# Warm sums that write over their own decays in PSUM, and full step sizes made ahead of a chunk's last two sums

## The chip, the cores and the metric

The kernel runs on all eight cores of one Trainium2 chip. Each core computes one half of the rows of one batch element, and the cores don't exchange anything. The metric is the device time of the slowest core in microseconds.

## What is computed

Everything is float32. For each of 4 batch elements, 128 rows come from a state space kernel and 512 rows from text; the 640 rows of width 1024 then go through a selective-scan mixer and a gated low-rank layer. What the change touches is the mixer's scan, here in the reference, cut down:

```python
proj = hidden_states @ W_in.T
u, gate = jnp.split(proj, 2, axis=-1)
...                                   # causal conv of 4 taps, silu, projections to dt, B, C
delta = jax.nn.softplus(dt @ Wdt.T + dt_bias)          # step sizes, [rows, 2048]

def step(state, xs):
    d_t, B_t, C_t, u_t = xs
    dA = jnp.exp(d_t[..., None] * A)                    # A: [2048, 16]
    state = dA * state + (d_t * u_t)[..., None] * B_t[:, None, :]
    y_t = jnp.einsum('bdn,bn->bd', state, C_t)
    return (state, y_t)
...
y = jnp.swapaxes(ys, 0, 1) + u * D_param
y = y * jax.nn.silu(gate)
return y @ W_out.T
```

## The kernel before, in words

The 2048 channels are 16 chunks (DC) of 128, which lie on the partitions; each has 16 states (N). A core holds 640 slots of rows (TOK): 320 "warm" slots (WARM), of which it needs only the state that they leave behind, and 320 "full" slots (FULL), which it puts out. For the warm slots no scan over time is made: the state at their end is one sum over 320 slots of drive times the decay from that slot to the end. For the full slots the recurrence runs as a scan along time.

The program has three parts: a front part (state space kernel, normalisation, projections, convolution), the scan part `scan_part`, and an output part. Everything that follows is in the scan part. States are taken in pairs (PAIR = 2), so a chunk is 8 pairs (PAIRS), and there are 128 pairs g in all, k = 2g being the number of the first state. Each engine runs its own list in order, and semaphores tie them together:

- **TensorE** makes the step sizes of a chunk before softplus, in two products of 320 columns: `step_product` (L1012) with FULL_SLOTS, into the bank `dt_ps`, and with WARM_SLOTS, into the same bank once ScalarE has copied the first out. The bank is shared with the gate's product (`gate_product`, L1019, eight pieces laid between the sums 2 to 9). For each state it adds a product to the bank `y_ps` (L1084: identity times `prod`); ahead of the first of a chunk it starts that bank with u times D (L1082). At fixed steps it also puts in pieces of the final projection (`unit_product`, L1043).
- **ScalarE** copies the step sizes out of PSUM (`step_x`, L791 for full, L794 for warm), takes their softplus in three parts (`step_size`), and makes the decays of each pair (`decays`): those of the second warm sum into the bank `second_warm` (L837), those of the first into the end of the pair's own two banks `place` (L843), then those of the scans of the pair's two states (L844, L846) with a zero ahead of each (L845). It runs one pair ahead of VectorE. It also takes the gate's sigmoid (L813, L816, L819, two parts behind pair 5 and one behind pair 6) and copies finished pieces of the projection out (L860).
- **GpSimd** makes `du`, step size times u (L903), once per chunk, and then `drive` (L918), du times B, one instruction per pair, in a ring of three (RING_U).
- **VectorE** takes for each pair: the scan (L951, in place over `place`, both states in one instruction of 642 elements); the two warm sums of the next pair (L945), each of 320 elements with its sum going to the element of `drive` at which that state's scan starts (`first_state`); and the product with C (L959) into a ring of two (RING_C), one half of which lies in the tile `s4T`. Once per chunk there come, behind scan 5 of the chunk (SPANS_AT), the sum that ends the step sizes of the next chunk and the scan that makes its distances to the end (`spans`, L928 and L932); behind product 6 (GATE_AT) the gate (L964); and behind the first product of the next chunk the finish (L970), which multiplies the chunk's result with its gate.

A warm sum is one `scalar_tensor_tensor` with an accumulator output; the profile shows it as two rows, the instruction and a DVE_READ_ACCUMULATOR. Its elementwise result isn't used by anybody. Before, both sums write it to one scratch row of 320 elements at the end of the SBUF tile `w_place` (`junk`), and each waits until the one ahead of it has ended: `need(dve, warm_ok, k)`.

Of the kernel before, what the change touches and what calls it, by code (L numbers as in the profile page):

```python
# [29 lines left out]
WARM = TOK // 2  # L30
FULL = TOK - WARM
D = 2048
DC = D // P
N = 16
# [29 lines left out]
FULL_SLOTS, WARM_SLOTS = "full", "warm"  # L64
# [13 lines left out]
W_PLACE = RING_W * KC * P + TXT_TILES * L + DC * RBC  # L78


def need(eng, sem, count):

    if count > 0:
        eng.wait_ge(sem, count)
# [543 lines left out]
def scan_part(nc, a, sem, keep):  # L628
# [4 lines left out]
    with ExitStack() as ctx:  # L633
# [8 lines left out]
        PAIR, SEG = 2, FULL + 1  # L642
# [12 lines left out]
        w_g, w_dt = sb("w_g_sb", [P, 2, KC, P]), keep["w_dt"]  # L655

        s4_room = s4T[:].rearrange("p k t -> p (k t)")
        g_sig, junk = s4_room[:, 0:FULL], keep["w_place"][:, W_PLACE - WARM:]

        own_prod = sb("prod", [P, PAIR * FULL])  # L660
        prod = [t.rearrange("p (m t) -> p m t", m=PAIR) for t in (s4_room[:, FULL:FULL + PAIR * FULL], own_prod[:])]
# [4 lines left out]
        warm_drive = lambda k: drive[:, (k // PAIR) % RING_U, SEG * (k % PAIR) + 1:SEG * (k % PAIR) + SEG]  # L666
# [256 lines left out]
        def _(dve):  # L923
# [11 lines left out]
            def warm(g):  # L935

                for m, decay in enumerate((first_warm(g), second_warm)):
                    k = PAIR * g + m
                    if m == 0:
                        dve.wait_ge(decay_ok, DECAYS * g + 2)  # L940
                    else:
                        dve.wait_ge(second_ok, g + 1)
                    dve.wait_ge(drive_ok, k + 1)
                    need(dve, warm_ok, k)
                    dve.scalar_tensor_tensor(out=junk, in0=decay, scalar=1.0, in1=warm_drive(k),  # L945
                                             op0=ALU.mult, op1=ALU.mult, accum_out=first_state(k)).then_inc(warm_ok, 1)

            def scan(g):
# [36 lines left out]
            dve.wait_ge(b_mm, 3)  # L985
            dve.tensor_copy(by_half(b_bc[:, 2, :]), spread_banks[2][:, :, 0:WARM]).then_inc(b_dve, 1)
            warm(0)
            for c in range(DC):
                for n in range(0, N, PAIR):
# [13 lines left out]
        @block.tensor  # L1003
        def _(pe):
            def step_product(half, c):
                if half == FULL_SLOTS:
                    need(pe, wdt_ld[c % 2], DMA * (c // 2))
                    need(pe, g_used, c - 1)
                    need(pe, dl_cp, 2 * c)
                elif c:  # L1010
                    pe.wait_ge(dl_cp, 2 * c + 1)
                pe.matmul(dt_ps if half == FULL_SLOTS else warm_dt(c), w_dt[:, c % 2, :], ssmT[0:R, WARM:] if half == FULL_SLOTS else ssmT[0:R, 0:WARM],  # L1012
                          start=True, stop=True).then_inc(dl_mm, 1)

            def gate_product(m, c):
                if m == 0:
                    pe.wait_ge(wg_ld[c % 2], DMA * (c // 2 + 1))
                    pe.wait_ge(dl_cp, 2 * min(c + 2, DC))
                mm = pe.matmul(g_ps, w_g[:, c % 2, m, :], xnT[:, m, WARM - HS:WARM - HS + FULL], start=(m == 0), stop=(m == KC - 1))  # L1019
                if m == KC - 1:  # L1020
                    mm.then_inc(g_mm, 1)

            def unit_product(k):
                j, c = unit_step[k]
                g, x, i = units[j]
                if c is None:


                    pe.wait_ge(unit_cp, j + (j > len(units) - 3))
                    pe.matmul(two(unit_ps[:]), ident[:], partial(j % len(O_UNITS)), start=True, stop=False)  # L1030
                    return
                halves = (0, 1) if x is None else (x,)
                if c == GROUPS[g][0]:
                    for half in halves:
                        pe.wait_ge(wo_ld[half], DMA * (g + 1))
                    if g == 0:
                        need(pe, unit_cp, j)
                        pe.wait_ge(dl_cp, 2)
                pe.wait_ge(y_ok, c + 1)
                n = O_SIZES[i]  # L1040
                for half in halves:
                    to = slice(n * half, n * half + n) if x is None else slice(0, n)
                    mm = pe.matmul(unit_ps[to], u_all[:, c, WARM + P * i:WARM + P * i + n], w_out[half][:, c - GROUPS[g][0], :],  # L1043
                                   start=(g == 0 and c == GROUPS[g][0]), stop=(c == GROUPS[g][-1]))
                if c == GROUPS[g][-1]:
                    mm.then_inc(unit_mm, 1)

            def spread(n):


                if n == 2:
                    pe.wait_ge(b_act, 1)
                elif n == 3:
                    pe.wait_ge(dl_cp, 2)
                elif n > 3:
                    pe.wait_ge(b_act, n - 1)
                for x in range(2):
                    last = pe.matmul(spread_banks[n][:, x, 0:WARM], ident[0:RBC, R + n:R + n + 1].broadcast_to([RBC, P]),
                                     ssmT[:, WARM * x:WARM * x + WARM], start=True, stop=True)
                last.then_inc(b_mm, 1)  # L1060

            step_product(FULL_SLOTS, 0)
            step_product(WARM_SLOTS, 0)
            for n in range(SPREAD):
                spread(n)
                if n == 3:
                    step_product(FULL_SLOTS, 1)
            pe.wait_ge(b_act, SPREAD - 1)
            for c in range(DC):
                for n in range(N):  # L1070
                    k = N * c + n
                    if n == 0 and c + 1 < DC:
                        step_product(WARM_SLOTS, c + 1)
                    if 2 <= n < 2 + KC:
                        gate_product(n - 2, c)
                    if k in unit_step:
                        unit_product(k)
                    if n == 0:

                        need(pe, y_ok, c)  # L1080
                        pe.wait_ge(diag_ok, c + 1)
                        pe.matmul(y_ps, d_diag[:, c % 2], u_all[:, c, WARM:], start=True, stop=False)  # L1082
                    pe.wait_ge(prod_ok, k // PAIR + 1)
                    pe.matmul(y_ps, ident[:], prod[(k // PAIR) % RING_C][:, k % PAIR], start=False, stop=(n == N - 1)).then_inc(sum_ok, 1)  # L1084
                    if n == N - 1 and c + 2 < DC:
                        step_product(FULL_SLOTS, c + 2)


def output_part(nc, a, sem, keep):
# [399 lines left out]
```

## Time and profile before

| what | value |
|---|---|
| median of 3 runs | 737.93 us (737.0 to 742.09) |
| profiled execution | 735.89 us |
| its span on the slowest core, core 3 | 734.1 us |
| spans of the eight cores | 724.1 to 734.1 us |
| VectorE busy | 618.1 us (84% of the span) |
| TensorE busy | 620.5 us (85%) |
| GpSimd busy | 426.8 us (58%) |
| ScalarE busy | 414.1 us (56%) |

The span runs from the first to the last instruction of a core; the time of the execution has about 2 us more around it. The shares are means over all three parts of the program. In rows of the trace the first number is the start in microseconds from the start of the span and the second the duration; "x4" means that four rows stand in one; what ended the idle time ahead of an instruction stands in brackets. Matmul durations are modelled and overlap each other. A float32 matmul shows as two rows. Line numbers are those of the kernel before.

### The profile page before, as it was taken

Reading aid. Unit: us, or ns where it says so; the run is one execution under the profiler, and the core shown is the slowest. Engines: PE = TensorE matmul, PEld = TensorE weight load, DVE = VectorE, ACT = ScalarE, POOL = GpSimd, SP = SyncE. Lnnn points to the kernel's source line nnn. Section 1 sums busy time; section 2 is a strip of 40 time slices with the busy share of each in tenths; the row PEclk is TensorE's granted clock in tenths of the full one; section 3 lists DMA queues with packets and bytes.
Section 4 is the critical chain, followed back from the end, with each engine's and each line's share of the span. In section 5 each row is a group of like instructions: output and inputs, shape, how many; then the busy total and the mean of one; then the engine's idle time right before and its main releaser. Section 6 shows DMA issues by size and latency. Waiting matters only on the chain. (4 is left out here: it accounts for less than half of the span.)

```text
span 734.1 us, 8004 instructions; the slowest of 8 cores (724.1 to 734.1 us)
## 1 busy us (share of the span) xinstructions
PE 620.5 (85%) x2248; PEld 339.8 (46%) x2248; DVE 618.1 (84%) x1179; ACT 414.1 (56%) x956; POOL 426.8 (58%) x170
## 2 busy tenths in 40 slices
PE   3999998999785786877988888868888979789997
PEld 2744443588542443434544344534445434434442
DVE  5999999378589999999999999999999999967321
ACT  2740114223575877767768778877877878632000
POOL 1170000000289889889898999998999998913000
PEclk9999999999976858858799999999999999998878
DMA  8212332363390060000000020100102000028001
GB/s 253 85 67 87 87 94 79 115 195 121 107 277 32 33 228 31 10 21 32 0 31 32 0 89 29 59 30 30 60 29 90 1 29 0 1 63 242 0 29 43
DMA packets 19409, 52.14 MB, mean 71 GB/s; under 512 B 4938, under 2 KB 6362, under 8 KB 18852
## 3 DMA queue, kind: packets, MB, share of 16 engines
q1 hardware_dynamic: 18644, 49.04, 21.4%
q10 hardware_dynamic: 720, 2.58, 1.2%
q8 instruction: 18, 0.29, 0.2%
q14 instruction: 27, 0.22, 0.1%
HBM read 49.73 MB, written 1.88 MB: 70 GB/s over the span
## 5 line engine op out<-in xcount | busy, mean ns | idle before, releaser
L918 POOL TENSOR_TENSOR drive<-du,raw_bc 128x1280 f32<-128x1280 f32 (+1 forms) x131 | 370.6, 2844 | 179.2 <-DVE du L931 146.1
L951 DVE TENSOR_TENSOR_SCAN place<-place,drive 128x642 f32<-128x642 f32 x128 | 191.1, 1493 | 0.1
L1084 PE MATMUL y_unit_ps<-prod,ident 128*128 128x320 f32 x256 | 103.3, 505 | 55.5 <-DVE prod L959 55.4
L565 PE MATMUL u_ps<-xnT,w_place 128*128 128x512 f32 (+1 forms) x304 | 113.7, 535 | 3.4 <-ACT raw_bc L248 2.6
L1084 PE MATMUL y_unit_ps<-s4T,ident 128*128 128x320 f32 x256 | 101.8, 500 | 16.3 <-DVE s4T L959 16.2
L837 ACT ACTIVATE second_warm<-span,a_par 128x320 f32<-128x320 f32 x128 | 68.1, 532 | 68.8 <-DVE w_place L945 67.6
L1084 PEld LDWEIGHTS y_unit_ps<-prod,ident 128*128 128x128 f32 x256 | 49.4, 209 | 108.8 <-DVE prod L959 85.0
L1019 PE MATMUL dt_ps<-xnT,w_g_sb 128*128 128x320 f32 x256 | 91.0, 437 | 0.0
L1084 PEld LDWEIGHTS y_unit_ps<-s4T,ident 128*128 128x128 f32 x256 | 52.3, 216 | 65.9 <-DVE s4T L959 39.3
L565 PEld LDWEIGHTS u_ps<-xnT,w_place 128*128 128x128 f32 x304 | 54.0, 198 | 60.2 <-issue 55.7
L945 DVE SCALAR_TENSOR_TENSOR w_place<-second_warm,drive 128x320 f32<-128x320 f32 x128 | 63.0, 492 | 18.2 <-POOL drive L918 1.4
L843 ACT ACTIVATE place<-span,a_par 128x320 f32<-128x320 f32 x128 | 68.0, 531 | 15.7 <-DVE s4T L959 0.4
L1043 PE MATMUL y_unit_ps<-w_place,u_all 128*128 128x512 f32 (+1 forms) x156 | 69.5, 616 | 0.1
L945 DVE SCALAR_TENSOR_TENSOR w_place<-place,drive 128x320 f32<-128x320 f32 x128 | 60.7, 474 | 8.5 <-ACT place L844 8.5
L846 ACT ACTIVATE place<-span,a_par 128x320 f32<-128x320 f32 x128 | 67.0, 523 | 0.0
L844 ACT ACTIVATE place<-span,a_par 128x320 f32<-128x320 f32 x128 | 65.8, 514 | 0.0
L1019 PEld LDWEIGHTS dt_ps<-xnT,w_g_sb 128*128 128x128 f32 x256 | 49.6, 194 | 21.2 <-issue 1.6
L959 DVE TENSOR_TENSOR prod<-place,c_bc 128x640 f32<-128x640 f32 x64 | 52.5, 820 | 0.0
L959 DVE TENSOR_TENSOR s4T<-place,c_bc 128x640 f32<-128x640 f32 x64 | 52.5, 820 | 0.0
L524 DVE SCALAR_TENSOR_TENSOR u_all<-raw_bc,conv_w,u_all 128x378 f32<-128x378 f32 (+1 forms) x96 | 45.7, 545 | 0.0
L248 ACT COPY raw_bc<-u_ps 128x512 f32<-128x512 f32 x16 | 9.4, 592 | 58.5 <-PE u_ps L565 58.5
L1012 PE MATMUL dt_ps<-ssmT,w_dt 64*128 64x320 f32 x62 | 31.7, 599 | 11.1 <-ACT span L791 10.0
(230 smaller groups left out, 755.0 us busy)
## 6 DMA issues: line engine op xcount, KB each, us to landing
w_place<-in_w_u SPq DMA_DIRECT2D x32, 512.0 KB, 3.5
w_g_sb<-in_w_g SPq DMA_DIRECT2D x16, 512.0 KB, 3.5
w_place<-in_w_out SPq DMA_DIRECT2D x4, 1024.0 KB, 5.1
w_place<-in_w_out SPq DMA_DIRECT2D x2, 1280.0 KB, 12.9
w_place<-in_rows ACTq DMA_DIRECT2D x4, 512.0 KB, 7.8
w_a_sb<-in_w_a SPq DMA_DIRECT2D x1, 2048.0 KB, 11.5
w_b_sb<-in_w_b SPq DMA_DIRECT2D x1, 2048.0 KB, 16.9
raw_bc<-bc_scr SPq DMA_DIRECT2D x3, 640.0 KB, 12.0
```

What stands on the lines that cost most here:

```text
L565: last = pe.matmul(out, w_u[:, j % RING_W, m, :], columns[:, m, :], start=(m == 0), stop=(m == KC - 1))
L837: act.activation(second_warm, span[:, c % 2, rest], ACT.Exp, scale=a_par[:, k + 1:k + 2]).then_inc(second_ok, 1)
L843: act.activation(first_warm(g), span[:, c % 2, rest], ACT.Exp, scale=a_par[:, k:k + 1]).then_inc(decay_ok, 1)
L844: act.activation(by_state(g)[:, 1, 1:], span[:, c % 2, step], ACT.Exp, scale=a_par[:, k + 1:k + 2]).then_inc(decay_ok, 1)
L846: act.activation(by_state(g)[:, 0, 1:], span[:, c % 2, step], ACT.Exp, scale=a_par[:, k:k + 1]).then_inc(decay_ok, 1)
L918: pool.tensor_tensor(rows_of(g)[:, n % PAIR:n % PAIR + many, :, 1:], by_half(du[:, c % 2]).unsqueeze(1).broadcast_to([P, many, 2, FULL]), ...
L945: dve.scalar_tensor_tensor(out=junk, in0=decay, scalar=1.0, in1=warm_drive(k), op0=ALU.mult, op1=ALU.mult, accum_out=first_state(k)).then_ ...
L951: dve.tensor_tensor_scan(pair_decay(g), pair_decay(g), full_drive(g), 0.0, ALU.mult, ALU.add).then_inc(scan_ok, 1)
L959: dve.tensor_tensor(prod[g % RING_C], by_state(g)[:, :, 1:], c_bc[:, k % N:k % N + PAIR], ALU.mult).then_inc(prod_ok, 1)
L1019: mm = pe.matmul(g_ps, w_g[:, c % 2, m, :], xnT[:, m, WARM - HS:WARM - HS + FULL], start=(m == 0), stop=(m == KC - 1))
L1043: mm = pe.matmul(unit_ps[to], u_all[:, c, WARM + P * i:WARM + P * i + n], w_out[half][:, c - GROUPS[g][0], :], start=(g == 0 and c == GROU ...
L1084: pe.matmul(y_ps, ident[:], prod[(k // PAIR) % RING_C][:, k % PAIR], start=False, stop=(n == N - 1)).then_inc(sum_ok, 1)
```

## The change

The scratch row is gone. A warm sum writes its elementwise result over the decays that it reads, in PSUM: the first over its part of `place`, the second over `second_warm`. With no row shared, it no longer waits for the warm sum ahead of it. The wait of the scan for both sums, and of ScalarE's decays for them, stay. And the product of the full step sizes of chunk c + 2 moves in TensorE's list: from behind the last sum of chunk c to ahead of the last two.

```diff
-        g_sig, junk = s4_room[:, 0:FULL], keep["w_place"][:, W_PLACE - WARM:]
+        g_sig = s4_room[:, 0:FULL]
...
                     dve.wait_ge(drive_ok, k + 1)
-                    need(dve, warm_ok, k)
-                    dve.scalar_tensor_tensor(out=junk, in0=decay, scalar=1.0, in1=warm_drive(k),
+                    dve.scalar_tensor_tensor(out=decay, in0=decay, scalar=1.0, in1=warm_drive(k),
                                              op0=ALU.mult, op1=ALU.mult, accum_out=first_state(k)).then_inc(warm_ok, 1)
...
                     if n == 0 and c + 1 < DC:
                         step_product(WARM_SLOTS, c + 1)
+                    if n == N - PAIR and c + 2 < DC:
+                        step_product(FULL_SLOTS, c + 2)
...
                     pe.matmul(y_ps, ident[:], prod[(k // PAIR) % RING_C][:, k % PAIR], start=False, stop=(n == N - 1)).then_inc(sum_ok, 1)
-                    if n == N - 1 and c + 2 < DC:
-                        step_product(FULL_SLOTS, c + 2)
```

TensorE's list at the end of a chunk, before. L1084 are the sums, L1012 the step sizes (full first, then warm), L1082 the start of the next chunk's bank:

```order
 L1084 MATMUL y_unit_ps<-prod,ident 128x320 [waits prod_ok] x2
 L1084 MATMUL y_unit_ps<-s4T,ident 128x320 [waits prod_ok] x2
 L1084 MATMUL y_unit_ps<-prod,ident 128x320 [waits prod_ok] x2
 L1012 MATMUL dt_ps<-ssmT,w_dt 128x320 [waits dl_cp,g_used,wdt_ld0]
 L1012 MATMUL dt_ps<-ssmT,w_dt 128x320 [waits dl_cp]
 L1082 MATMUL y_unit_ps<-u_all,d_diag 128x320 [waits diag_ok,y_ok]
```

The same place after the change, where these are L1085, L1011 and L1083:

```order
 L1085 MATMUL y_unit_ps<-prod,ident 128x320 [waits prod_ok] x2
 L1085 MATMUL y_unit_ps<-s4T,ident 128x320 [waits prod_ok] x2
 L1011 MATMUL dt_ps<-ssmT,w_dt 128x320 [waits dl_cp,g_used,wdt_ld0]
 L1085 MATMUL y_unit_ps<-prod,ident 128x320 [waits prod_ok] x2
 L1011 MATMUL dt_ps<-ssmT,w_dt 128x320 [waits dl_cp]
 L1083 MATMUL y_unit_ps<-u_all,d_diag 128x320 [waits diag_ok,y_ok]
```

The full step sizes, with all three of their waits, have gone ahead of sums 14 and 15; the warm ones stay behind them.

VectorE's list in a pair, before: the two warm sums, the product of the pair ahead, and the scan (which this list, too, calls SCALAR_TENSOR_TENSOR):

```order
 L945 SCALAR_TENSOR_TENSOR w_place,drive<-place,drive 128x320 [waits warm_ok,drive_ok,decay_ok]
 L945 SCALAR_TENSOR_TENSOR w_place,drive<-second_warm,drive 128x320 [waits warm_ok,drive_ok,second_ok]
 L959 TENSOR_TENSOR s4T<-place,c_bc 128x640 [waits sum_ok,scan_ok]
 L951 SCALAR_TENSOR_TENSOR place<-place,drive 128x642 [waits warm_ok,decay_ok]
```

And after:

```order
 L944 SCALAR_TENSOR_TENSOR place,drive<-place,drive 128x320 [waits drive_ok,decay_ok]
 L944 SCALAR_TENSOR_TENSOR second_warm,drive<-second_warm,drive 128x320 [waits drive_ok,second_ok]
 L958 TENSOR_TENSOR s4T<-place,c_bc 128x640 [waits sum_ok,scan_ok]
 L950 SCALAR_TENSOR_TENSOR place<-place,drive 128x642 [waits warm_ok,decay_ok]
```

The order is the same; warm_ok is gone from both warm sums, and their first output is the tile that they read.

## Rows read from the trace of the kernel before

**Rows 1.** Windows, 381 to 632 us: busy us (instructions), then PEclk, DMA, GB/s.

```profile
core 3: us, PE busy (x) PEld busy (x) DVE busy (x) ACT busy (x) POOL busy (x), PEclk, DMA share, GB/s
381.00:632.00 251.00, 209.90 (x640) 109.88 (x640) 240.30 (x469) 195.85 (x457) 227.16 (x82) 0.98 0.10 35
```

**Rows 2.** Timeline, VectorE: finishes of chunks 0, 3, 13 and 14.

```profile
237.08 0.48 DVE L970 TENSOR_TENSOR u_all<-y_unit_ps,s_gate 128x320 f32<-128x320 f32 x1
...
323.33 0.48 DVE L970 TENSOR_TENSOR u_all<-y_unit_ps,s_gate 128x320 f32<-128x320 f32 x1
...
603.90 0.48 DVE L970 TENSOR_TENSOR u_all<-y_unit_ps,s_gate 128x320 f32<-128x320 f32 x1
604.29 1.49 DVE L951 TENSOR_TENSOR_SCAN place<-place,drive 128x642 f32<-128x642 f32 x1
...
631.61 0.48 DVE L970 TENSOR_TENSOR u_all<-y_unit_ps,s_gate 128x320 f32<-128x320 f32 x1
```

**Rows 3.** Timeline, VectorE: one pair, from scan to scan.

```profile
302.35 1.49 DVE L951 TENSOR_TENSOR_SCAN place<-place,drive 128x642 f32<-128x642 f32 x1
303.75 0.47 DVE L945 SCALAR_TENSOR_TENSOR w_place<-place,drive 128x320 f32<-128x320 f32 x1
304.15 0.08 DVE L945 DVE_READ_ACCUMULATOR w_place<-place,drive 128x1 f32 x1
304.36 0.49 DVE L945 SCALAR_TENSOR_TENSOR w_place<-second_warm,drive 128x320 f32<-128x320 f32 x1
304.78 0.08 DVE L945 DVE_READ_ACCUMULATOR w_place<-second_warm,drive 128x1 f32 x1
304.78 0.82 DVE L959 TENSOR_TENSOR prod<-place,c_bc 128x640 f32<-128x640 f32 x1
305.51 1.49 DVE L951 TENSOR_TENSOR_SCAN place<-place,drive 128x642 f32<-128x642 f32 x1
```

**Rows 4.** Groups by line and form, VectorE: busy us, mean ns, idle before.

```profile
L951 DVE TENSOR_TENSOR_SCAN place<-place,drive 128x642 f32<-128x642 f32 x128 | 191.1, 1493 | 0.1
L945 DVE SCALAR_TENSOR_TENSOR w_place<-second_warm,drive 128x320 f32<-128x320 f32 x128 | 63.0, 492 | 18.2 <-POOL drive L918 1.4
L945 DVE SCALAR_TENSOR_TENSOR w_place<-place,drive 128x320 f32<-128x320 f32 x128 | 60.7, 474 | 8.5 <-ACT place L844 8.5
...
L932 DVE TENSOR_TENSOR_SCAN span<-ones,span 128x319 f32<-128x319 f32 x16 | 13.1, 822 | 0.5
```

**Rows 5.** Timeline, TensorE, ScalarE, VectorE: the turn of chunk 3 to 4.

```profile
320.30 2.50 PE L1084 MATMUL y_unit_ps<-prod,ident 128*128 128x320 f32 x4 [1.06 <-DVE prod L959]
322.73 1.43 PE L1012 MATMUL dt_ps<-ssmT,w_dt 64*128 64x320 f32 x2
...
324.19 0.53 ACT L791 ACTIVATE span<-dt_ps,dt_bias 128x320 f32<-128x320 f32 x1 [2.39 <-PE dt_ps L1012]
...
325.52 0.52 ACT L844 ACTIVATE place<-span,a_par 128x320 f32<-128x320 f32 x1
...
326.08 0.49 DVE L945 SCALAR_TENSOR_TENSOR w_place<-place,drive 128x320 f32<-128x320 f32 x1 [0.85 <-ACT place L844]
```

**Rows 6.** Timeline, GpSimd and VectorE around L928, in two chunks.

```profile
218.21 5.75 POOL L918 TENSOR_TENSOR drive<-du,raw_bc 128x1280 f32<-128x1280 f32 x2 [0.66 <-DMA raw_bc<-bc_scr]
224.72 2.11 POOL L903 TENSOR_TENSOR du<-span,u_all 128x640 f32<-128x640 f32 x1 [0.76 <-DVE span L928]
226.97 11.47 POOL L918 TENSOR_TENSOR drive<-du,raw_bc 128x1280 f32<-128x1280 f32 x4
...
221.83 2.81 DVE L928 SCALAR_TENSOR_TENSOR span<-span,sp_tmp 128x640 f32<-128x640 f32 x1
...
420.83 2.91 POOL L918 TENSOR_TENSOR drive<-du,raw_bc 128x1280 f32<-128x1280 f32 x1 [0.25 <-DVE place L951]
...
423.85 0.81 DVE L928 SCALAR_TENSOR_TENSOR span<-span,sp_tmp 128x640 f32<-128x640 f32 x1
...
425.43 0.47 DVE L945 SCALAR_TENSOR_TENSOR w_place<-place,drive 128x320 f32<-128x320 f32 x1
```

## The prediction

> **What bounds the kernel now.** I read the windows by stage first, then the starts of one VectorE instruction that comes once per chunk, then one period of VectorE row by row, and last the other engines around the end of a chunk. All rows are of core 3, the slowest.
>
> In the windows [rows 1] the reader is to see VectorE busy for 240.3 of 251 us between 381 and 632 us, with GpSimd next (227.2) and TensorE and ScalarE behind (209.9, 195.9). The scan part (about 197 to 656 us of the span) is therefore VectorE's. It finishes a chunk with L970, once each: 237.08 is chunk 0, 631.61 is chunk 14 [rows 2], so 14 chunks take 394.53 us. They are of two kinds. 603.90 to 631.61 is 27.71 us; 237.08 to 323.33 is three chunks of 28.75 us. 14 times 27.71 is 387.9, so 6.6 us of the stretch are the excess of the slower kind.
>
> One period of VectorE holds a pair of states [rows 3]: scan at 302.35, first warm sum at 303.75 (1.40 later), second at 304.36 (0.61), product at 304.78 (0.42), next scan at 305.51 (0.73). That is 3.16 to 3.17 us. A chunk has eight pairs (25.3), the gate and the finish at 0.40 each (603.90 to 604.29 is a finish), and the step-size sum and its scan (423.85 to 425.43, 1.58; [rows 6]): 27.7, which is the period of the faster kind. So nothing but VectorE's own instructions bounds those chunks, and each 0.1 us per pair is 0.8 us per chunk.
>
> The two warm sums are the same instruction on the same sizes, yet behind the first stand 0.61 us and behind the second 0.42. Behind the first, its accumulator read runs 304.15 to 304.23 and the engine then idles 0.13 us until the second may start; behind the second, the product starts at the same instant as the accumulator read (304.78). The difference is the wait on warm_ok, which the code has only because both write the same scratch row. By line it is the 18.2 us of idle time ahead of the second sum, of which just 1.4 belong to GpSimd [rows 4].
>
> The slower kind of chunk has one more wait. TensorE ends its last two sums and only then makes the full step sizes (322.73); ScalarE waited 2.39 us for them, from 321.80 to 324.19; so it gave the next decays late (L844 at 325.52), and VectorE stood 0.85 us at 326.08 [rows 5]. The waits of this sort on L844 sum to 8.5 us, 2.6 of which are one at 209 us in the start-up.
>
> **The change, part by part.** I sum against the profiled execution: 735.89 us with a span of 734.1. The median of the three runs is 737.93, so 2.0 us are added at the end.
>
> *The wait between the warm sums goes.* The best that can come of it is that the second sum starts as the product does now, with the accumulator read: 0.61 becomes 0.40 (303.75 to 304.15). It would then also run without an idle engine ahead of it, as the first does, so its 0.42 becomes 0.40 too. That is 0.23 us per pair; the pair falls from 3.17 to 2.94. The least is nothing. In between, if the second sum had to let the accumulator read end (0.08), 0.15 us per pair. I take 0.23, because the product behind the second sum shows the spacing with just such a read between.
>
> The Trainium skill has a rule against this: VectorE: DVE Perf Modes, "The DRAIN you can't avoid", says that the engine's pipeline empties after each instruction anyhow and that a semaphore costs nothing extra. By it this part would bring nothing; by the row of 304.78 it brings 0.19 us and more.
>
> *The elementwise result goes to PSUM, in place.* No warm sum writes PSUM before. The nearest rows are the two scans [rows 4]: 642 elements from and to PSUM in 1493 ns, 319 elements from and to SBUF in 822. Both fit 2.08 ns per element plus 159 ns, so writing PSUM adds no fixed time. What they don't show is a write each cycle. Low end: 0, as for the scan; high end: the scan's pace per element, 320 x 2.08 ns plus 0.07 us of spacing, 0.74 in place of 0.40 for each of 256 sums. I take 0, since the scan's pace is the same in SBUF and so is the scan's own. The first sum writes the half of its tile behind the decays that ScalarE is still filling, and reads it there already, so no new meeting of engines is made.
>
> *Full step sizes ahead of the last two sums.* Nothing is added: the same two passes, moved ahead of two sums. TensorE is idle there, 1.06 us ahead of the last two sums at 320.30, against about 1.2 us that the two passes take in the slower kind of chunk; what it must wait for, g_used, comes from the gate, 0.40 us behind the product that its sums 12 and 13 need. ScalarE's copy then starts where its decays end (321.80), 2.4 us earlier, and next decays are not late. The 0.85 us of the slower chunks go: 6.6 us over 14 chunks. If that cover were gone, the last two sums would come up to 1.2 us later (322.73 to 324.19 less a semaphore), and only the finish waits for those.
>
> *What is late next.* 27.71 less 8 x 0.23 is 25.87 us per chunk for VectorE. GpSimd now comes close. The step-size sum at L928 reads two SBUF tensors, and it can't run beside a drive: at 221.83 it was issued while GpSimd ran two drives until 223.96, and took 2.81 us in place of 0.81, that is from 223.83, 0.13 before GpSimd's recorded end [rows 6]. GpSimd's du waits for that sum (0.89 us from 223.83 to 224.72), takes 2.25 to the first drive (226.97), and four drives take 11.47. One turn is 0.89 + 2.25 + 22.9 - 0.13 = 25.9 us: du can't start before the sum, and the sum not before the last drive ends. Today the last drive ends at 423.74, 0.11 us ahead of the sum at 423.85, so it already just fits. With both loops at 25.9 I take 26.0 us per chunk, that is 1.0 us of the gain (14 x 0.1, less rounding) given back.
>
> The Trainium skill (SBUF — State Buffer, "Who interferes with whom") says that a VectorE instruction with two SBUF inputs and a GpSimd one that reads SBUF exclude each other for the whole of the first; the 2.81 us agree. If they ran side by side, the chunk would be 25.87.
>
> Sum: 14 x (27.71 - 26.0) = 23.9, and 6.6 of ScalarE's wait, 30.5. Before 237 us the first chunk is held by GpSimd's drives and the stalled sum; only the four pairs behind it gain, 0.9. Behind 631.61 six pairs gain 1.4. Together 32.8 us; the parts before 197 and behind 656 us stay. 735.89 - 32.8 = 703.1, and 2.0 more for the median: 705.
>
> **The rivals.**
> A, the accumulator read holds the next sum: 0.15 per pair. Chunk 27.71 - 1.2 = 26.5, gain 16.8 + 6.6 + 1.5 = 24.9, time 713. For it: no row shows a sum with an accumulator directly behind such a read. Against it: the product does start with one.
> B, ScalarE's wait stays, or another takes its place (the gate's sigmoid or the copy of a finished projection, now with 0.23 us less room per pair): 6.6 us less gain, time 712. For it: ScalarE is busy 196 of 251 us and only the pauses in between give way. Against it: 251 less 196 us is 55 us of pauses in nine chunks, 0.76 per pair on the mean, of which 0.23 go; and the 1.58 us of step-size work on VectorE, once a chunk, hide one late batch of decays.
> C, the wait cost nothing of its own and the engine refills anyhow, which is the skill's rule above as a mechanism here: only 6.6 us, time 731. The 0.13 us of idle time against none speak against it.
> D, slower: the in-place write runs at the scan's pace. The pair is 1.40 + 0.74 + 0.74 + 0.74 = 3.62 in place of 3.17; 128 x 0.45 = 58 less 6.6 gives 51 us more, time 789. It decides from 0.54 us per sum: at 0.515 the pair is as long as now, and 6.6 us over 256 sums is 0.025. For it: PSUM is read and written in the same bank each cycle, which no row shows. Against it: the scan's 2.08 ns are the same in SBUF, so they are the scan's.
>
> **How the numbers follow.** Forecast 0.66, A 0.16, B 0.08, C 0.05, D 0.05. The forecast's own range is 701 (both loops at 25.87 and a little) to 711 (26.4 per chunk, waits of ScalarE in some chunks). A, with part of B on top, reaches 722. C and D are left out. A measurement of this kernel tells about 1% from no change, 730.6 us: forecast, A and B are faster, 0.90; C is within, 0.05; D is slower, 0.05.
>
> **What would show it.** The second warm sum starts 0.40 us behind the first, with no idle time; both last 474 ns; pairs are 2.94 apart. L970 comes each 26.0 us in all chunks. ScalarE's wait for the step sizes is gone, and with it VectorE's at L844. L928 takes 0.9 to 1.1 us in most chunks, with GpSimd's last drive ending inside it. Wrong if warm sums last over 500 ns (D), if a gap of 0.08 stays (A), of 0.13 (C), or if idle time ahead of L844 sums to over 5 us (B).

## The result and the profile after

| | before | changed | ratio (95% interval) |
|---|---|---|---|
| median of 4 runs each | 740.01 us | 711.14 us | 0.9619 (0.956 to 0.9677) |
| profiled execution | 735.89 us | 710.7 us | |
| its span, slowest core | 734.1 us (core 3) | 708.9 us (core 4) | |
| spans of the eight cores | 724.1 to 734.1 us | 693.1 to 708.9 us | |
| predicted | | 705.0 us | 701 to 722 |

The kernel is 3.8% faster by the ratio, which leaves out executions in which the cores of one die ran markedly slower at a lower granted clock (one of the changed kernel's four); the medians take them in. The forecast's sum ended at 703.1 us for the profiled execution, and 710.7 came: 7.6 us of the expected 32.8 are missing. The finishes of the chunks are L969 now. Timeline, VectorE, changed kernel, core 4: chunks 0, 5, 6, 8, 9, 14 and 15 (in brackets what the engine waited for).

```profile
234.43 0.47 DVE L969 TENSOR_TENSOR u_all<-y_unit_ps,s_gate 128x320 f32<-128x320 f32 x1
...
366.37 0.48 DVE L969 TENSOR_TENSOR u_all<-y_unit_ps,s_gate 128x320 f32<-128x320 f32 x1
393.48 0.49 DVE L969 TENSOR_TENSOR u_all<-y_unit_ps,s_gate 128x320 f32<-128x320 f32 x1 [0.80 <-PE y_unit_ps L1085]
...
473.98 0.48 DVE L969 TENSOR_TENSOR u_all<-y_unit_ps,s_gate 128x320 f32<-128x320 f32 x1
500.22 0.48 DVE L969 TENSOR_TENSOR u_all<-y_unit_ps,s_gate 128x320 f32<-128x320 f32 x1
...
605.11 0.48 DVE L969 TENSOR_TENSOR u_all<-y_unit_ps,s_gate 128x320 f32<-128x320 f32 x1
628.46 0.49 DVE L969 TENSOR_TENSOR u_all<-y_unit_ps,s_gate 128x320 f32<-128x320 f32 x1 [2.35 <-PE y_unit_ps L1085]
```

From 473.98 to 500.22 a chunk takes 26.24 us; [rows 2] had 27.71. The chunk from 366.37 to 393.48 takes 27.11, and the one behind it 28.05 (to 421.53). Laid beside [rows 2], stretch by stretch, slowest core against slowest core:

| stretch | before | changed | difference | forecast |
|---|---|---|---|---|
| start to first warm sum | 199.46 | 197.60 | -1.86 | 0 |
| to the finish of chunk 0 | 37.62 | 36.83 | -0.79 | -0.9 |
| finish 0 to finish 14 | 394.53 | 370.68 | -23.85 | -30.5 |
| finish 14 to 15 | 23.60 | 23.35 | -0.25 | -1.4 |
| the rest | 78.89 | 80.44 | +1.55 | 0 |

One pair of VectorE, changed kernel, beside [rows 3]:

```profile
477.35 1.49 DVE L950 TENSOR_TENSOR_SCAN place<-place,drive 128x642 f32<-128x642 f32 x1
478.75 0.47 DVE L944 SCALAR_TENSOR_TENSOR place<-place,drive 128x320 f32<-128x320 f32 x1
479.14 0.14 DVE L944 DVE_READ_ACCUMULATOR place<-place,drive 128x1 f32 x1
479.14 0.53 DVE L944 SCALAR_TENSOR_TENSOR second_warm<-second_warm,drive 128x320 f32<-128x320 f32 x1
479.59 0.14 DVE L944 DVE_READ_ACCUMULATOR second_warm<-second_warm,drive 128x1 f32 x1
479.59 0.82 DVE L958 TENSOR_TENSOR s4T<-place,c_bc 128x640 f32<-128x640 f32 x1
480.33 1.49 DVE L950 TENSOR_TENSOR_SCAN place<-place,drive 128x642 f32<-128x642 f32 x1
```

The second sum starts with the accumulator read of the first, 0.39 us behind its start, as forecast. But the read lasts 0.14 us instead of 0.08 and the second sum 0.53 instead of 0.47, so 0.45 us stand behind it and not 0.40. The pair takes 2.98 us; the forecast had 2.94. The groups by line and form (busy us, mean ns, idle ahead) say the same of all 128 pairs, beside [rows 4]:

```profile
L944 DVE SCALAR_TENSOR_TENSOR second_warm<-second_warm,drive 128x320 f32<-128x320 f32 x128 | 67.8, 530 | 1.2 <-POOL drive L918 1.2
L944 DVE SCALAR_TENSOR_TENSOR place<-place,drive 128x320 f32<-128x320 f32 x128 | 60.7, 474 | 3.8 <-ACT place L844 3.8
```

The idle time ahead of the second sum fell from 18.2 to 1.2 us, all GpSimd's; the idle time behind ScalarE's L844 from 8.5 to 3.8, of which 3.5 belong to the start-up (0.78 at 197.60 and 2.69 at 207.35).

### The profile page after: what moved, and what is told of

It is laid out like the page before. It is cut to its first block and busy times, and to the rows that moved or that the text cites. A ratio compares the mean times of both kernels' runs of the same rounds, so it can differ in the third digit from the quotient of the medians.

```text
span 708.9 us, 8004 instructions; the slowest of 8 cores (693.1 to 708.9 us)
## 1 busy us (share of the span) xinstructions
PE 614.3 (87%) x2248; PEld 337.8 (48%) x2248; DVE 612.2 (86%) x1179; ACT 414.8 (59%) x956; POOL 426.1 (60%) x170
## 5 line engine op out<-in xcount | busy, mean ns | idle before, releaser
L1085 PE MATMUL y_unit_ps<-prod,ident 128*128 128x320 f32 x256 | 101.1, 496 | 40.3 <-DVE prod L958 40.2
L1085 PE MATMUL y_unit_ps<-s4T,ident 128*128 128x320 f32 x256 | 99.4, 489 | 16.0 <-DVE s4T L958 16.0
L1085 PEld LDWEIGHTS y_unit_ps<-prod,ident 128*128 128x128 f32 x256 | 49.2, 207 | 91.6 <-DVE prod L958 68.7
L1085 PEld LDWEIGHTS y_unit_ps<-s4T,ident 128*128 128x128 f32 x256 | 51.3, 210 | 62.5 <-DVE s4T L958 36.8
L1042 PE MATMUL y_unit_ps<-w_place,u_all 128*128 128x512 f32 (+1 forms) x156 | 68.8, 617 | 0.6 <-DVE u_all L969 0.6
L944 DVE SCALAR_TENSOR_TENSOR second_warm<-second_warm,drive 128x320 f32<-128x320 f32 x128 | 67.8, 530 | 1.2 <-POOL drive L918 1.2
L844 ACT ACTIVATE place<-span,a_par 128x320 f32<-128x320 f32 x128 | 65.6, 513 | 0.0
L944 DVE SCALAR_TENSOR_TENSOR place<-place,drive 128x320 f32<-128x320 f32 x128 | 60.7, 474 | 3.8 <-ACT place L844 3.8
L903 POOL TENSOR_TENSOR du<-span,u_all 128x640 f32<-128x640 f32 x15 | 31.5, 2103 | 11.4 <-DVE span L928 11.4
```

What stands on the lines that cost most here:

```text
L844: act.activation(by_state(g)[:, 1, 1:], span[:, c % 2, step], ACT.Exp, scale=a_par[:, k + 1:k + 2]).then_inc(decay_ok, 1)
L944: dve.scalar_tensor_tensor(out=decay, in0=decay, scalar=1.0, in1=warm_drive(k), op0=ALU.mult, op1=ALU.mult, accum_out=first_state(k)).then ...
```

## The experiments

Two numbers are read from each kernel: its time, and the *scan part*, which is the time from the first warm sum to the last finish, as the mean over the eight cores of the profiled execution. The second is the better measure of this change, because the time of the slowest core takes in an output part that is 66 to 72 us long on some cores and 76 to 81 on others (below). It falls from 458.6 us before to 428.75 in the changed kernel, by 29.8. On the slowest core it fell by 24.9 alone (455.8 to 430.9), because core 3 was among the quickest there before (cores 455.2 to 462.4) and core 4 the slowest after (426.8 to 430.9). The runs were made on more than one chip; the scan part of the changed kernel is the same within 0.2 us in its three profiles (428.75, 428.6, 428.7), so it can be compared across them.

| kernel | time, us | before on the same chip | ratio (95%) | scan part, us |
|---|---|---|---|---|
| wait_kept | 729.68 | 732.9 | 0.9964 (0.9931 to 0.9997) | 456.35 |
| two_rows | 698.99 | 732.9 | 0.9531 (0.9501 to 0.9562) | 424.1 |
| sums_only | 714.56 | 732.9 | 0.9731 (0.9692 to 0.9769) | 436.6 |
| steps_only | 724.55 | 732.9 | 0.9879 (0.985 to 0.9909) | 449.7 |
| changed_again | 711.24 | 741.25 | 0.9587 (0.9557 to 0.9617) | 428.6 |
| filled | 707.44 | 741.25 | 0.9527 (0.9464 to 0.959) | 428.4 |
| two_rows_filled | 706.29 | 741.25 | 0.9507 (0.9462 to 0.9552) | 424.5 |
| short_du | 707.25 | 741.25 | 0.9516 (0.9477 to 0.9555) | 425.2 |
| changed_third | 710.29 | 743.22 | 0.9565 (0.9543 to 0.9588) | 428.7 |
| two_rows_again | 708.54 | 743.22 | 0.9536 (0.9518 to 0.9553) | 425.0 |
| two_rows_late | 714.66 | 743.22 | 0.9619 (0.9587 to 0.9651) | 430.2 |

changed_again and changed_third are the changed kernel as it is, two_rows_again is two_rows as it is.

### Is it the wait, or the place of the output?

wait_kept is the changed kernel with the wait put back. The first warm sum, the second and the moved step sizes are all as changed, apart from this line.

```diff
+                    need(dve, warm_ok, k)
                     dve.scalar_tensor_tensor(out=decay, in0=decay, scalar=1.0, in1=warm_drive(k),
```

> The changed kernel with the wait of each warm sum for the one ahead put back; the sums still write in place in PSUM. Theory 1 (the gain is the wait): the second sum starts 0.61 us behind the first again, pairs are 3.17 us, every chunk 27.7, and the time is that of the kernel before less only what the early step sizes bring, 0.99 of it, 733 to 736 us. Theory 2 (the wait costs nothing of its own, the engine empties anyhow, and the gain is from elsewhere): pairs stay at 2.98 and the time at 711.

Timeline, VectorE, wait_kept:

```profile
474.12 0.48 DVE L945 SCALAR_TENSOR_TENSOR place<-place,drive 128x320 f32<-128x320 f32 x1
474.51 0.14 DVE L945 DVE_READ_ACCUMULATOR place<-place,drive 128x1 f32 x1
474.79 0.50 DVE L945 SCALAR_TENSOR_TENSOR second_warm<-second_warm,drive 128x320 f32<-128x320 f32 x1
475.20 0.14 DVE L945 DVE_READ_ACCUMULATOR second_warm<-second_warm,drive 128x1 f32 x1
475.20 0.82 DVE L959 TENSOR_TENSOR s4T<-place,c_bc 128x640 f32<-128x640 f32 x1
```

The second sum starts 0.67 us behind the first, which is 0.28 us later than in the changed kernel (0.39), and 17.9 us of idle time stand ahead of the second sums again. The scan part is 27.6 us longer than the changed kernel's. So the wait is what the gain of the warm sums comes from, and the theory that a wait is free falls. The chunk came out at 28.1 us and not at 27.7, and the time at 0.996 of the kernel before and not at 0.99: with the wait, the longer accumulator read is paid in full as well.

two_rows takes the wait away in another manner: each of the two sums has a scratch row of its own in SBUF, and waits only for the sum two ahead. The rest is as changed.

```diff
+        in_two = lambda t: t.rearrange("p (x t) -> p x t", x=2)
+        junks = (in_two(keep["w_place"][:, W_PLACE - WARM:]), xnT[:, 0:2, 0:WARM // 2])
...
-                    dve.scalar_tensor_tensor(out=decay, in0=decay, scalar=1.0, in1=warm_drive(k),
+                    need(dve, warm_ok, k - 1)
+                    dve.scalar_tensor_tensor(out=junks[m], in0=in_two(decay), scalar=1.0, in1=in_two(warm_drive(k)),
```

> The changed kernel, but the warm sums write to SBUF again, the two of a pair to two separate scratch rows, so that no fresh wait is needed (a sum waits for the one two ahead, which has long ended). Theory 1 (only the wait mattered, and the 0.05 us that the second sum now takes longer come from two accumulator sums standing back to back): pairs 2.98, second sum still about 530 ns, time 711. Theory 2 (those 0.05 us are the price of writing PSUM): second sum 474 to 492 ns, pairs 2.94, chunks 25.9, time 706 or less.

Timeline, VectorE, two_rows:

```profile
473.69 1.50 DVE L953 TENSOR_TENSOR_SCAN place<-place,drive 128x642 f32<-128x642 f32 x1
475.09 0.48 DVE L947 SCALAR_TENSOR_TENSOR w_place<-place,drive 128x320 f32<-128x320 f32 x1
475.49 0.09 DVE L947 DVE_READ_ACCUMULATOR w_place<-place,drive 128x1 f32 x1
475.49 0.49 DVE L947 SCALAR_TENSOR_TENSOR xnT<-second_warm,drive 128x320 f32<-128x320 f32 x1
475.90 0.09 DVE L947 DVE_READ_ACCUMULATOR xnT<-second_warm,drive 128x1 f32 x1
475.90 0.82 DVE L961 TENSOR_TENSOR prod<-place,c_bc 128x640 f32<-128x640 f32 x1
476.63 1.49 DVE L953 TENSOR_TENSOR_SCAN place<-place,drive 128x642 f32<-128x642 f32 x1
```

The read is back at 0.09 us, the second sum starts with it at 0.40, its mean is 485 ns against 530, and the pair is the 2.94 us of the forecast. The chunk takes 26.01. What the changed kernel pays beyond that is the price of an accumulator sum that writes PSUM: 0.03 us per pair (median over all cores 2.977 against 2.946). Over the scan part two_rows is 4.7 us shorter than the changed kernel here, and two_rows_again, on the same chip as changed_third, 3.7, where 4 to 5 were expected. In the time of the slowest core that is hard to tell: the ratios of changed_third and two_rows_again overlap. The 698.99 us of two_rows also come with a profile in which no core had the long output part; in that of two_rows_again four had it.

### Do the two parts of the change add up?

sums_only has the sums in place and the step sizes where they were; steps_only is the kernel before with only the step sizes moved.

```diff
-                    if n == N - PAIR and c + 2 < DC:
-                        step_product(FULL_SLOTS, c + 2)
                     pe.wait_ge(prod_ok, k + 1)
...
+                    if n == N - 1 and c + 2 < DC:
+                        step_product(FULL_SLOTS, c + 2)
```

> In-place sums without the wait, but the full step sizes at their old place, behind the last sum of a chunk. Theory 1 (the two parts add up): ScalarE waits 2.4 us for them in the chunks in which TensorE runs at its lower clock, VectorE then 0.9 to 1.1 us, so 6 to 8 us more than both parts together, 717 to 719 us. Rival (the shorter pair leaves ScalarE no room, so every chunk pays): 0.3 to 1.1 us in all 14 chunks, 721 to 726 us.

Timeline, ScalarE and VectorE, sums_only:

```profile
266.33 0.53 ACT L791 ACTIVATE span<-dt_ps,dt_bias 128x320 f32<-128x320 f32 x1 [2.40 <-PE dt_ps L1011]
...
268.21 0.50 DVE L944 SCALAR_TENSOR_TENSOR place<-place,drive 128x320 f32<-128x320 f32 x1 [1.06 <-ACT place L844]
```

This is the chain of [rows 5], as long as before: ScalarE waits 2.40 us for the step sizes, and VectorE 1.06 behind it. The early chunks take 27.39 us, most of the later ones 26.22 as in the changed kernel.

> The kernel before with only the full step sizes moved ahead of the last two sums. Theory 1: pairs of 3.17 us, all chunks at 27.7, ScalarE's wait for the step sizes and VectorE's 0.85 us at L844 gone, 6 us less than before, 731 to 734 us (0.992). Rival (another wait of ScalarE takes its place): chunks of 28.7 remain, the time is that of before.

In steps_only all chunks take 27.7 to 27.8 us (the first 27.9), also the early ones. The move gains 8.9 us of scan part on the kernel before and 7.9 on top of the sums; part of that are chunks of up to 31.8 us that the kernel before had on some cores, and steps_only on none. The sums gain 22.0 alone and 21.0 behind the move. Alone they sum to 30.9, together they bring 29.8: the parts add up, and neither needs the other.

### What makes chunks 6 and 7 long, and does TensorE's clock?

Only some cores have these long chunks, and not in each run. Timeline, TensorE, changed kernel, core 4, end of chunk 6:

```profile
389.76 0.81 PE L1085 MATMUL y_unit_ps<-prod,ident 128*128 128x320 f32 x2 [1.30 <-DVE prod L958]
390.50 1.58 PE L1042 MATMUL y_unit_ps<-w_place,u_all 128*64 128x512 f32 x4
392.01 1.44 PE L1085 MATMUL y_unit_ps<-prod,ident 128*128 128x320 f32 x2
```

The granted clock stood at 0.5, which is 1.2 GHz, from 391 to 398 us: two sums take 1.44 us at 392.01 that took 0.81 at 389.76. Pieces of the final projection (L1042, the first at 353.8) lie in this stretch too, and then the finish at 393.48 is 0.80 us late. filled gives TensorE idle products where it would stand still, to keep the clock up; they stop at the first piece of the projection.

```diff
+                    if 1 <= c and n % PAIR and k + 2 < min(unit_step):
+                        for _ in range(1 if 2 <= n < 2 + KC else 2):
+                            pe.matmul(unit_ps[:, 0:FULL], ident[:], xnT[:, 2, 0:FULL], start=True, stop=True)
```

> The changed kernel unaltered, on the chip of the runs beside it, so that the others can be set against it. Every theory: 0.96 of the kernel before, 700 to 711 us, pairs of 2.98 us and chunks of 26.2 us; on some cores one or two long chunks near 380 to 420 us.

> The changed kernel with one or two idle products of 320 columns per pair on TensorE, into the bank that the final projection uses later, from chunk 1 to the first piece of that projection in chunk 5. Theory 1 (the long chunks near 380 to 420 us, 27.1 and 28.1 in place of 26.2, come of TensorE's lower clock when the projection starts): no finish and no product of VectorE waits for TensorE there, all chunks 26.2, 1 to 3 us less on the slowest core than the changed kernel beside it. Rival (it is the amount of TensorE's work in these chunks that is too much): the long chunks stay, time the same. A further risk: the extra work delays sums and costs time.

> The two scratch rows in SBUF of the run two_rows and the idle products of the run filled. If both hold, this is the fastest: 0.95 of the kernel before, pairs of 2.94, chunks of 26.0 without exception. If TensorE's work, and not its clock, makes long chunks, the faster pairs make them longer and the time is above that of two_rows, 0.955 or more.

filled is 428.4 us in the scan part, changed_again 428.6: no gain. But changed_again had no core with a long chunk this time, so there was nothing to win, and the run doesn't tell. In two_rows_filled three cores still waited for TensorE in the stretch (2.1 us at most), each with 3.4 to 6.8 us at the lower clock, on core 5 from 392: the idle products had ended some 37 us before, so they couldn't keep the clock up there.

All the profiles taken together say more. In the three of the changed kernel, five of 24 cores have a long chunk 6, and just these five were granted 1.2 GHz in the last 3 us ahead of its end. In all thirteen profiles, 43 of the finishes of chunks 5 to 14 waited more than 0.2 us for TensorE, and ahead of each the clock had been at 1.2 GHz within 6 us. It isn't enough alone: in steps_only and wait_kept, whose pairs take 3.17 and 3.22 us, 33 finishes had it ahead of them and none waited. That the long chunks go together with a lowered clock is shown; that it causes them is argued. What they cost is 2.7 us on the slowest core of the profile after, and nothing on six of its cores.

For the early chunks filled does tell. Windows from 262 to 341 us, core 0, changed kernel and filled (columns as in [rows 1]):

```profile
262.00:341.00 79.00, 65.29 (x163) 36.16 (x163) 78.78 (x157) 63.22 (x147) 75.43 (x28) 0.76 0.16 59
```

```profile
262.00:341.00 79.00, 71.18 (x235) 43.88 (x234) 78.90 (x158) 63.48 (x148) 75.87 (x28) 0.96 0.09 30
```

TensorE has more to do in filled and a higher granted clock, 0.96 for 0.76, and chunks 2 to 4 take 26.22 us on every core, where the changed kernel takes 26.35 in most: the finish, which came 0.12 us late behind TensorE's last sum, is on time. So there the lower clock is the cause, and costs 0.13 us a chunk.

### Does GpSimd's turn hold the chunk?

The forecast took 26.0 us per chunk and not 25.87, because one turn of GpSimd (du, eight drives, the wait for L928) came to 25.9. two_rows runs at 26.01. short_du is two_rows with du made for only 128 of the 640 columns from chunk 2 on, so that the turn is 1.1 us shorter. It leaves out the other columns, and the drives use old values there.

```diff
-                    pool.tensor_tensor(du[:, c % 2], span[:, c % 2, both_steps], u_all[:, c], ALU.mult).then_inc(du_ok, 1)
+                    some = slice(0, TOK) if c == 1 else slice(0, P)
+                    pool.tensor_tensor(du[:, c % 2, some], span[:, c % 2, both_steps][:, some], u_all[:, c, some], ALU.mult).then_inc(du_ok, 1)
```

> The run two_rows with GpSimd's du cut to 128 of 640 elements from chunk 2 on (the rest of du is left as it was, so the sums and scans run on old numbers; all other work is done). It takes some 1.2 us out of GpSimd's turn of 25.9 us per chunk. Theory 1 (GpSimd's turn, by way of the port that L928 shares with it, holds the chunk of two_rows at 26.0 us where VectorE's own instructions sum to 25.9): L928 lasts 0.81 us in every chunk, chunks 25.9, 1 to 2 us less than two_rows. Rival (VectorE's own instructions make the 26.0): chunks and time unchanged.

Timeline, GpSimd and VectorE, changed kernel:

```profile
481.96 5.90 POOL L918 TENSOR_TENSOR drive<-du,raw_bc 128x1280 f32<-128x1280 f32 x2
...
487.69 0.85 DVE L928 SCALAR_TENSOR_TENSOR span<-span,sp_tmp 128x640 f32<-128x640 f32 x1
...
488.62 2.11 POOL L903 TENSOR_TENSOR du<-span,u_all 128x640 f32<-128x640 f32 x1 [0.76 <-DVE span L928]
```

And short_du:

```profile
482.65 5.92 POOL L921 TENSOR_TENSOR drive<-du,raw_bc 128x1280 f32<-128x1280 f32 x2
...
488.37 0.88 DVE L931 SCALAR_TENSOR_TENSOR span<-span,sp_tmp 128x640 f32<-128x640 f32 x1
...
489.33 1.03 POOL L906 TENSOR_TENSOR du<-span,u_all 128x128 f32<-128x128 f32 x1 [0.76 <-DVE span L931]
```

du takes 1.03 us instead of 2.11, and the chunk is still 26.01 (finishes at 448.71 and 474.72), with 0.88 us for the step-size sum. So GpSimd's turn doesn't hold the chunk: my theory falls. VectorE's own steps make the 26.01; from start to start, eight pairs of 2.945, the gate and the finish at 0.40 each, 0.92 for the step-size sum and 0.74 for its scan come to 26.02. The drives aren't one unbroken turn, they are let go one by one as VectorE's scans free the ring. The last drive ahead of L928 starts when a scan ends and lasts 2.9, whatever du took. That drive does overlap the sum by a little: 481.96 + 5.90 less 0.13 is 487.73, the sum was issued at 487.69, and it is 0.04 us longer than 0.81. In short_du the same arithmetic gives 488.44 against 488.37, 0.07.

two_rows_late moves the step-size sum and its scan (L928 and L932) behind the warm sums and the product of that pair, so that the drive has ended by then.

```diff
-                    if n == SPANS_AT and c + 1 < DC:
-                        spans(c + 1)
...
+                    if n == SPANS_AT and c + 1 < DC:
+                        spans(c + 1)
```

> The changed kernel unaltered, beside the next two on one chip: 0.959 to 0.962 of the kernel before, pairs of 2.98 us, chunks of 26.2 us.

> The run two_rows once more, now on one chip with the changed kernel. If a PSUM output costs 0.04 us per pair and nothing else differs, the scan part is 4 to 5 us shorter than the changed kernel's on the mean over the cores, and the time 0.952 to 0.956 of the kernel before. If its first time of 0.953 came only from TensorE's clock in the output part, which was low on no core there, the ratio is that of the changed kernel.

> The run two_rows with the step-size sum and its scan (L928, L932) moved behind the second warm sum and the product of the same pair, 1.5 us later, when GpSimd's last drive of the chunk has ended. Theory 1 (what stretches L928 to 0.88 us in two_rows and short_du is the drive that GpSimd starts when scan 4 lets go of the ring, 2.9 us long whatever du takes): L928 lasts 0.81 us, chunks 25.9 in place of 26.0, about 1 us less. Rival (du comes 1.5 us later, and GpSimd, whose turn is then 25.9 us plus nothing, holds the next drives back): VectorE waits for drives at the start of chunks, time the same or more.

Timeline, VectorE, two_rows_late:

```profile
477.01 0.49 DVE L972 TENSOR_TENSOR u_all<-y_unit_ps,s_gate 128x320 f32<-128x320 f32 x1 [2.17 <-PE y_unit_ps L1088]
...
492.29 0.81 DVE L930 SCALAR_TENSOR_TENSOR span<-span,sp_tmp 128x640 f32<-128x640 f32 x1
```

The sum takes 0.81 us now, so the overlap was what stretched it, and chunks in which nothing waits take about 25.95 us against 26.01, as expected. But finishes wait for TensorE, up to 2.17 us, and the scan part is 5.2 us longer than that of two_rows_again (430.2 against 425.0). The 1 us that was hoped for didn't come, and it wasn't GpSimd's drives that were late, as the rival had it, but TensorE's sums. Timeline, TensorE, two_rows_late, core 0, and the window from 385 to 388 us (columns as in [rows 1]):

```profile
385.19 2.39 PE L1088 MATMUL y_unit_ps<-s4T,ident 128*128 128x320 f32 x4 [2.35 <-DVE s4T L961]
```

```profile
385.00:388.00 3.00, 2.81 (x5) 1.56 (x6) 3.00 (x8) 2.51 (x8) 3.00 (x2) 0.56 0.00 0
```

TensorE now stands idle for 2.3 us ahead of sum 12 of a chunk, whose product the moved pieces delay; in two_rows_again they delayed that of sum 10, and it stood 1.6 (medians). On core 0 the granted clock falls at 385.3, 412.6 and 440.0 us, each at the end of such an idle time (385.19, 412.71, 440.00), though not every fall has one beside it. Between the finishes of chunks 4 and 14 the clock stood at 1.2 GHz for 17 to 45 us of a core, against 0 to 13 in two_rows_again, and each of the 25 finishes that waited more than 0.2 us had it within the 6 us ahead. That the loss comes by way of the clock is argued from these rows; no run tested it.

## Why the prediction was right, and where not

The range held the time; the likeliest value was 6.1 us too low. By its steps:

- **The wait between the sums costs 0.21 us, and goes.** Right. The second sum follows at 0.39, rival A's gap for the accumulator read isn't there, and wait_kept brings the loss back. The rule of the Trainium skill (VectorE: DVE Perf Modes, "The DRAIN you can't avoid"), which was rival C, doesn't hold for this wait: by it wait_kept would have been as quick as the changed kernel, and it is 27.6 us slower in the scan part. In the rows the waiting sum starts 0.14 us behind the end of the read (474.51 and 0.14, then 474.79), and the one without a wait at the read's start. The same page of the Trainium skill says in "Two Vector instructions with no wait between them" what makes an instruction start only when all earlier ones have ended; the second sum of the changed kernel, at 479.14 while the first ran until 479.22, is one that isn't held.
- **The output in PSUM costs nothing.** Wrong in size. It is 0.03 us per pair, well short of the high end of 0.34 per sum; 3.7 to 4.7 us in the scan part by two_rows. I argued from the two scans: 2.08 ns per element and a fixed time of 159 ns fit both. But a pace and a fixed time can be fitted to any two rows, so these don't show that the fixed time is the same in both memories; that was put in and not read. And they show nothing of a sum: what differs is the accumulator read, and no row showed it for a sum into PSUM. This is the main missed term: 14 chunks at 26.22 instead of 26.0 are 3.1 of the 7.6 us (0.25 a chunk for the pairs, less 0.03 for a step-size sum of 0.85 instead of 0.88). Rival D is out, though its sign, a warm sum over 500 ns, came (530): the sums stand 0.39 and 0.45 us apart from what follows and not 0.74, so that sign was set too low.
- **The moved step sizes take ScalarE's wait and VectorE's 0.85 away, 6.6 us.** Right. Where it was read, on core 3, the 14 chunks take 388.6 us in steps_only and took 394.5 before: 6.0 us. The mean over the cores is higher, 8.9 us of scan part alone and 7.9 on top of the sums, because other cores had longer chunks to lose. The working is looser than the number: the 6.6 us aren't one kind of chunk with one wait of 0.85. On core 3 VectorE stood 0.86 us behind ScalarE in five of the 14 chunks and 0.18 to 0.30 in three, 5.1 us in all. The wait at L791, 20.4 us over 14 chunks before, is gone, and rival B all but didn't come: in the 14 chunks the decays are late once, by 0.36 us at 410.60 in the long chunk 7, behind ScalarE's copy of a projection piece. From 235 to 628 us nearly all of ScalarE's idle time is spent waiting for VectorE (57 of 63 us).
- **GpSimd's turn becomes as long as VectorE's, 26.0 in place of 25.87.** Wrong as a mechanism; that two_rows runs at 26.01 is luck. short_du took 1.1 us out of the turn and nothing changed. What was missed is that a pair saves 0.225 us and not 0.23, and that the step-size sum takes 0.88 us instead of 0.81. The forecast had that sum at 0.9 to 1.1 in most chunks; in the changed kernel it takes 0.85. The prediction also says that GpSimd's turn gives back 1.0 us, but its sum, with 26.0 for 25.87, gives back 14 x 0.13 = 1.8. The port rule of the Trainium skill behind it (SBUF — State Buffer, "Who interferes with whom") agrees with the trace, by the 0.04 to 0.07 us above, but the price in a chunk is that and no more.
- **14 like chunks.** The early ones took 26.35 and the first 26.66, 0.9 us in sum over the steady ones, and chunks 6 and 7 were 2.7 us longer on this core. That TensorE's lower clock comes ahead of these wasn't foreseen. With 3.1 and 2.7 the 0.9 make the 6.65 us that the 14 chunks lack.
- **The six pairs behind the finish of chunk 14 gain 1.4.** They gained 0.25. VectorE was quicker there, but the last finish waits for TensorE's sums (2.35 us; before 1.44), so the gain ended in a wait. On five of the eight cores it didn't, and the stretch takes 22.43 us, 1.2 less than before.
- **Front and output parts unchanged.** -1.86 and +1.55 us on the slowest core, neither of them put down to the change: the start of the first warm sum lies between 197.4 and 200.7 us on the eight cores after and between 197.6 and 200.0 before, and the output part varies with TensorE's clock, as below.

That accounts for the whole 7.6 us: 6.65 from the 14 chunks, 0.1 ahead of them, 1.15 behind, 1.55 in the output part, less 1.86 in the front. Taken by the scan part's mean over the cores instead, the forecast's 32.8 stands against 29.8 measured, and 34.5 for two_rows (458.6 to 424.1).

## What to carry to other kernels

Look for two instructions of one engine that are tied by a semaphore only because they share a scratch output: for a sum with accumulator the tie cost 0.2 us each time, and a second scratch row, or writing over an input that nobody needs any more, takes it away. Of the two, the row in SBUF is the quicker where there is room. And before a second engine's turn is called a bound, ask which of its instructions are let go by the first engine: a turn whose parts wait for that engine is no loop of its own.

## What the runs showed of the hardware

- A VectorE sum with accumulator output whose elementwise result goes to PSUM has an accumulator read of 0.14 us instead of 0.08 to 0.09, and a second such sum right behind it lasts 530 ns instead of 485. The first of two, behind a scan, lasts 474 in either case.
- In the output part TensorE's granted clock stood at about 0.8 of full speed for most of the stretch on some cores, and at 1.0 on others for most of it, always on both of two neighbouring cores (0 and 1, 2 and 3, and so on). Changed kernel, 630 to 690 us, core 0 and core 4 (columns as in [rows 1]):

```profile
630.00:690.00 60.00, 56.42 (x230) 27.95 (x232) 27.89 (x78) 7.19 (x18) 5.74 (x4) 1.00 0.35 111
```

```profile
630.00:690.00 60.00, 57.50 (x198) 28.02 (x198) 25.51 (x73) 6.70 (x17) 5.48 (x4) 0.79 0.31 102
```

  In the same 60 us, TensorE was busy as long on both, and got through 230 instructions on core 0 and 198 on core 4. The part takes 66 to 72 us at the one and 76 to 81 at the other. The number of cores with the lower clock in the profiled execution was 2 before, 6 in the changed kernel, 2 and 4 in its repetitions, 0 in two_rows, 4 in two_rows_again, 8 in short_du and two_rows_late, 6 in filled and two_rows_filled, 2 in wait_kept, and 0 in sums_only and steps_only. The four with 0, 0, 0 and 2 were made on one chip, so the chip may matter. It is no property of an edit, since unaltered kernels differ in it. It moves the time of the slowest core by up to 10 us, 1.4%, which is as much as some of the edits here. The Trainium skill (TensorE: Matmul & The Clock Gate, "Seeing it yourself") tells of a peak-current limit that takes a whole die to 13/16 of the clock, 0.8125, and holds it while the load lasts. The level of 0.79 to 0.81 agrees with that. The place doesn't: in the profile after, cores 0 and 1 stood at 1.0 from 630 to 690 us while cores 2 and 3 of the same die stood at 0.83 and 0.81. What decides which cores get it, and in which execution, stays open.
